# The first pair's queries made per head in all four strips, in an attention kernel on one core

**Profiler page.** How to read it: one execution, slowest core, us unless ns; L and a number is a source line. 1 busy time by engine, 2 the same in 40 slices (tenths; PEclk the granted TensorE clock), 3 DMA queues, 4 the chain that set the end, 5 groups by cost and what they waited for, 6 DMA issues and landing times. The chain is left out here.

```text
span 1124.1 us, 25089 instructions
## 1 busy us (share of the span) xinstructions
PE 1092.4 (97%) x9344; PEld 791.5 (70%) x9344; DVE 1010.4 (90%) x1773; ACT 1016.1 (90%) x1812; POOL 457.5 (41%) x368
## 2 busy tenths in 40 slices
PE   6699999999999999999999999999999999999997
PEld 5467777777777677777677777777777777766664
DVE  4789999999999999999999999999999999989995
ACT  3799999999999999999999999999999999989994
POOL 2023254452444523355432444534255442344433
PEclk9899999999999999999999999999999999999999
DMA  8996699777996689876898668987689777975444
GB/s 252 270 311 198 198 313 289 241 244 231 277 312 222 197 272 317 267 232 195 274 341 261 205 216 290 300 291 207 197 308 281 255 215 222 293 223 157 141 122 104
DMA packets 156999, 273.77 MB, mean 244 GB/s; under 512 B 16080, under 2 KB 90320, under 8 KB 156880
## 3 DMA queue, kind: packets, MB, share of 16 engines
q1 hardware_dynamic: 156880, 272.17, 77.6%
HBM read 122.16 MB, written 78.64 MB: 179 GB/s over the span
## 5 line engine op out<-in xcount | busy, mean ns | idle before, releaser
L875 DVE CUSTOM_DVE_ANT_0 neg_logits<-score,adj_log 128x1024 f32<-128x1024 f32 x512 | 616.6, 1210 | 51.1 <-PE score L577 49.6
L756 ACT ACTIVATE neg_logits<-neg_logits,neg_max 128x1024 f32<-128x1024 f32 x512 | 592.7, 1158 | 46.7 <-DVE neg_max L875 41.7
L606 PEld LDWEIGHTS ring<-ident,neg_logits 128*128 128x128 f32 x3072 | 357.8, 141 | 133.4 <-issue 74.3
L606 PE MATMUL ring<-ident,neg_logits 128*128 128x128 f32 x3072 | 450.1, 276 | 1.0 <-ACT probs_T L810 0.9
L810 ACT COPY probs_T<-ring 128x512 f32<-128x512 f32 x576 | 319.1, 584 | 28.7 <-PE ring L606 27.2
L1007 POOL TENSOR_SCALAR adj_log<-adj_log 128x1024 f32<-128x1024 f32 x64 | 177.8, 2778 | 310.3 <-DMA adj_log<-adj 310.3
L577 PE MATMUL score<-k_stack,q_early 128*128 128x512 f32 x768 | 270.1, 434 | 12.1 <-DMA q_early<-q_parts 5.4
L635 PE MATMUL attn<-probs_T,v_sb 128*32 128x256 f32 x4096 | 273.5, 385 | 0.1
L635 PEld LDWEIGHTS attn<-probs_T,v_sb 128*32 128x32 f32 x4096 | 107.5, 109 | 93.0 <-issue 48.7
L890 DVE STREAM_TRANSPOSE turned_probs<-neg_logits 128x1024 f32<-128x1024 f32 x128 | 158.5, 1238 | 2.5 <-DMA probs_T<-turned_probs 2.5
L958 DVE COPY probs_T<-ring 128x512 f32<-128x512 f32 x192 | 130.9, 682 | 27.6 <-PE ring L606 27.5
(11 more groups left out here) (63 smaller groups left out, 854.9 us busy)
## 6 DMA issues: line engine op xcount, KB each, us to landing
probs_T<-turned_probs SPq DMA_DIRECT2D x512, 128.0 KB, 3.8
adj_log<-adj SPq DMA_DIRECT2D x64, 512.0 KB, 5.8
k_parts<-proj_out SPq DMA_DIRECT2D x56, 512.0 KB, 5.6
q_parts<-proj_out SPq DMA_DIRECT2D x56, 512.0 KB, 5.7
k_stack<-k_parts SPq DMA_DIRECT2D x28, 1024.0 KB, 7.2
q_early<-q_parts SPq DMA_DIRECT2D x32, 512.0 KB, 5.6
x_raw<-xT SPq DMA_DIRECT2D x16, 512.0 KB, 6.7
q_early<-q_parts SPq DMA_DIRECT2D x32, 256.0 KB, 3.3
```

What stands on the lines that cost most here:

```text
L606: mm = nc.tensor.transpose(bank[:, k * P:(k + 1) * P], neg_logits[j % LSLOTS][:, kt * P:(kt + 1) * P], ident[:])
L756: nc.scalar.activation(neg_logits[j % LSLOTS][:], neg_logits[j % LSLOTS][:], ACT.Exp, bias=neg_max[j % LSLOTS][:], scale=-1.0, accum_out=r ...
L875: nc.vector.tensor_tensor_reduce(neg_logits[j % LSLOTS][:], score[j % 2][:], adj_log[(QT * g + t) % ADJ_SLOTS][:], -1.0, NEVER, ALU.add, A ...
```

**Old kernel.**

- median of 3 runs: 1124.75 us (1123.18 to 1125.19)
- the profiled execution: 1125.92 us, its span 1124.1 us
- busy, share of the span: PE 97%, PEld 70%, DVE 90%, ACT 90%, POOL 41%
- ScalarE: high part of 512 columns (L737) / of half an x (L724): 0.69 / 1.06 us
- VectorE: low part of 512 columns (L842) / of half an x (L829): 0.75 / 1.22 us
- key transfers within the core (L354), four for each head: from 15.63 to 41.3 us on the queue's engine

**Computes.**

```python
q = (x @ Wq.T + bq).reshape(b, n, H, DK).transpose(0, 2, 1, 3)   # k, v likewise
logits = jnp.einsum('bhqd,bhkd->bhqk', q, k) / np.sqrt(DK)
logits = logits + jnp.log(jnp.clip(adj, ADJ_MIN, None))[:, None, :, :]
attn = jax.nn.softmax(logits, axis=-1)
out = jnp.einsum('bhqk,bhkd->bhqd', attn, v)
out = out.transpose(0, 2, 1, 3).reshape(b, n, d) @ Wo.T + bo
return _layer_norm(x + out, gamma, beta)
```

**Modification.** The order of the start becomes: keys; the first pair's queries of each head, written by TensorE into all four strips at once; then the first score, values, second score, values, third score, and the projections of the first sequence's other queries. For the direct queries each head's 32 columns of Wq are repeated four times and read with a step of four (48 matmuls of 256 columns). ScalarE puts the high part in all strips and VectorE overwrites the lower two with the low part. The stores and loads of the first pair's queries are gone. Which strips hold high and low parts is swapped between q and k.

```diff
-FIRST_ORDER = ((0, 0), (1, 0), (0, 2), (0, 1), (1, 1), (0, 3), (1, 2), (1, 3))
+FIRST_KEYS = ((0, 0), (1, 0), (0, 1), (1, 1))
+FIRST_QUERIES = ((0, 2), (0, 3), (1, 2), (1, 3))
+DIRECT = (0, 4, 3, 5, 2, 1, 7, 6)
...
+        def four_times(w, c, m):
+            return w[:, c, m * P:(m + 1) * P].unsqueeze(1).broadcast_to([P, GROUPS, P])
...
+            for strip in range(GROUPS):
+                sp.dma_start(bq_head[strip * DK:(strip + 1) * DK], bq.rearrange("(d h) m -> d h m", h=QH)).then_inc(head_biases_in, 16)
...
-            place_keys(0)
-            store_first(2, 0, PAIR, first_stored[0])
...
-            load_q_early(0, 0)
...
-            load_q_early(0, 1)
...
-            load_q_late(0)
+            sp.wait_ge(proj_done, 2)
+            place_keys(0)
+            sp.wait_ge(proj_done, 4)
+            place_keys(4)
+            place_keys(3)
+            place_keys(5)
             sp.wait_ge(x_lo_ready, 1)
             load_x(x_raw, 1, 0)
...
+            def direct_queries(n):
+                m, hh = divmod(DIRECT[n], QH)
+                if n >= len(first_banks):
+                    pe.wait_ge(direct_done, n - len(first_banks) + 1)
...
+                terms = [(wp, xp, c) for c in range(DC)
+                         for wp, xp in ((wq_head_hi, x_hi), (wq_head_hi, x_lo), (wq_head_lo, x_hi))]
+                for s, (wp, xp, c) in enumerate(terms):
+                    mm = nc.tensor.matmul(first_banks[n % len(first_banks)][:, 0:PAIR], wp[:, c, m].rearrange("p s n -> p (s n)")[:, hh:GROUPS * P:QH],
+                                          xp[:, c, 0:PAIR], start=(s == 0), stop=(s == len(terms) - 1))
+                mm.then_inc(direct_ready, 1)
...
-            for j in range(AHEAD):
-                scores(0, 0, j, True)
+            pe.wait_ge(proj_done, len(FIRST_KEYS))
+            scores(0, 0, 0, True)
...
+            first_values(0)
+            first_values(1)
+            scores(0, 0, 1, True)
+            first_values(2)
+            first_values(3)
+            scores(0, 0, 2, True)
+            for n in range(len(FIRST_QUERIES)):
+                first_queries(n)
...
+            def direct_high(n):
+                head = DIRECT[n]
+                m, hh = divmod(head, QH)
+                act.wait_ge(direct_ready, n + 1)
+                nc.scalar.activation((q_early[:, head, :] if head < EARLY else q_late[:, head - EARLY, :]),
+                                     first_banks[n % len(first_banks)][:, 0:PAIR], ACT.Identity,
+                                     bias=bqs_head[:, hh, m:m + 1]).then_inc(direct_hi_done, 1)
...
-            split_x(x_raw, 1, 0)
             log_adjacency(0, 0)
             for j in range(EXP_AHEAD):
                 exponential(0, j)
+            for n, (h, o) in enumerate(FIRST_QUERIES):
+                first = 0 if h else PAIR
+                high_part(q_out[h][:, o % DC, 0, first:TOK], first_banks[n][:, 0:TOK - first],
+                          len(FIRST_KEYS) + len(FIRST_VALUES) + n + 1, o)
+            split_x(x_raw, 1, 0)
...
+            logits(0, 0)
+            first_values(0)
+            first_values(1)
+            logits(0, 1)
+            first_values(2)
+            first_values(3)
+            logits(0, 2)
+            for n, (h, o) in enumerate(FIRST_QUERIES):
+                first = 0 if h else PAIR
+                low_part(q_out[h][:, o % DC, 1, first:TOK], q_out[h][:, o % DC, 0, first:TOK],
+                         first_banks[n][:, 0:TOK - first], len(FIRST_KEYS) + n + 1, o)
             split_x(x_raw, 1, 0)
-            for j in range(AHEAD):
-                logits(0, j)
```

More of the change, by code:

```diff
@@ L144, in graph_attention @@
     v_dram = nc.dram_tensor("v_scratch", (B * N, D), F32, kind="Internal").ap()
-    q_store = q_dram.rearrange("(m r l p) t -> p m r l t", r=2, l=2, m=DC)
-    k_store = k_dram.rearrange("(m l r p) t -> p m l r t", r=2, l=2, m=DC)
+    q_store = q_dram.rearrange("(m l r p) t -> p m l r t", r=2, l=2, m=DC)
+    k_store = k_dram.rearrange("(m r l p) t -> p m r l t", r=2, l=2, m=DC)
     with ExitStack() as ctx:
@@ L158, in graph_attention @@
         bk_col = sb("bk_col", [P, DC])
+        bq_head = sb("bq_head", [P, QH, DC])
+        bqs_head = sb("bqs_head", [P, QH, DC])
         bv_row = sb("bv_row", [P, D])
@@ L174, in graph_attention @@
         x_lo = sb("x_lo", [P, DC, TOK], F32R)
+        with ExitStack() as early:
+            wq_head_hi = sb("wq_head_hi", [P, DC, QUADS, GROUPS, P], F32R, early)
+            wq_head_lo = sb("wq_head_lo", [P, DC, QUADS, GROUPS, P], F32R, early)
         turned_probs = sb("turned_probs", [P, GROUPS, len(TURNED_HEADS), KT, QT, DK])
@@ L210, in graph_attention @@
         attn = ctx.enter_context(nc.psum_tensor("attn", [P, TOK], F32))
+        first_banks = ring + [attn]
         weights_in = [sem(f"weights_in_{n}") for n in "kqv"]
@@ L218, in graph_attention @@
         w_lo_ready = sem("w_lo_ready")
+        head_hi_ready = sem("head_hi_ready")
+        head_lo_ready = sem("head_lo_ready")
         xT_loaded = [sem(f"xT_loaded{h}") for h in range(HALVES)]
@@ L224, in graph_attention @@
         proj_done = sem("proj_done")
-        first_stored = [sem(f"first_stored{m}") for m in range(DC)]
+        head_biases_in = sem("head_biases_in")
+        direct_ready = sem("direct_ready")
+        direct_hi_done = sem("direct_hi_done")
+        direct_done = sem("direct_done")
         queries_stored = sem("queries_stored")
@@ L347, in store_parts @@
                 for r in range(2):
-                    dst = k_store[:, m, :, r, tokens] if o < 2 else q_store[:, m, r, :, tokens]
+                    dst = k_store[:, m, r, :, tokens] if o < 2 else q_store[:, m, :, r, tokens]
                     sp.dma_start(dst, parts.bitcast(F32)).then_inc(sem, 16)
@@ L354, in place_keys, with store_first_queries @@
                     sp.dma_start(k_stack[strip * DK:(strip + 1) * DK, head, :].bitcast(F32),
-                                 k_first[head % QH:P:QH, head // QH, strip // 2, :].bitcast(F32)
+                                 k_first[head % QH:P:QH, head // QH, strip % 2, :].bitcast(F32)
                                  ).then_inc(k_placed[head], 16)
[L358 to L363, removed]
+            def store_first_queries(n, first):
+                h, o = FIRST_QUERIES[n]
+                sp.wait_ge(proj_done, len(FIRST_KEYS) + len(FIRST_VALUES) + n + 1)
+                store_parts(o, o % DC, slice(h * TOK + first, (h + 1) * TOK), q_out[h][:, o % DC, :, first:TOK], queries_stored)
             for n in range(QT):
                 load_adj(n)
+            sp.wait_ge(proj_done, 2)
[4 more added lines that the diff above has]
+            place_keys(5)
             sp.wait_ge(x_lo_ready, 1)
             load_x(x_raw, 1, 0)
-            sp.wait_ge(proj_done, 2)
-            place_keys(0)
-            store_first(2, 0, PAIR, first_stored[0])
[L373 to L376, removed]
-            load_q_early(0, 0)
-            place_keys(3)
-            sp.wait_ge(first_stored[1], 16 * 2)
-            load_q_early(0, 1)
-            place_keys(5)
             place_keys(2)
             place_keys(1)
-            load_q_late(0)
             place_keys(7)
             place_keys(6)
[L388 to L391, removed]
+            store_first_queries(0, PAIR)
+            store_first_queries(1, PAIR)
+            store_first_queries(2, 0)
+            store_first_queries(3, 0)
             for n in range(QT, ADJ_SLOTS):
@@ L507, in _, with channel_projection @@
         def _(pe):
-            def channel_projection(bank, hi, lo, o):
+            def channel_projection(bank, hi, lo, o, first=0):
                 w, m = o // 2, o % DC
@@ L514, in channel_projection @@
                 for s, (wp, xp, c) in enumerate(terms):
-                    mm = nc.tensor.matmul(bank, wp[w][:, c, m * P:(m + 1) * P], xp[:, c, :],
+                    mm = nc.tensor.matmul(bank, wp[w][:, c, m * P:(m + 1) * P], xp[:, c, first:TOK],
                                           start=(s == 0), stop=(s == len(terms) - 1))
@@ L532, in _ @@
             first_x = ((x_hi, x_lo), (x_hi1, x_lo1))
-            for n, (h, o) in enumerate(FIRST_ORDER):
+            for n, (h, o) in enumerate(FIRST_KEYS):
                 if n < HALVES:
@@ L536, in _, with first_values, first_queries @@
                     pe.wait_ge(x_lo_ready, h + 1)
[L538 to L555, removed]
+                    pe.wait_ge(w_hi_ready, 1)
+                    pe.wait_ge(w_lo_ready, 1)
+                channel_projection(proj[:, n, :], *first_x[h], o)
+            def direct_queries(n):
+                m, hh = divmod(DIRECT[n], QH)
+                if n >= len(first_banks):
+                    pe.wait_ge(direct_done, n - len(first_banks) + 1)
+                if n < QUADS:
+                    pe.wait_ge(head_hi_ready, DC * (m + 1))
+                    pe.wait_ge(head_lo_ready, DC * (m + 1))
+                terms = [(wp, xp, c) for c in range(DC)
```

(93 more changed lines are left out.)

**Forecast.** It took the engines as nearly full from the loop on, so a start about 2.2 us earlier (about 1 us from the fourth logits, more from the clock) would pass to the end: 1122.5 us, range 1118.8 to 1126.2.

**Effect.** Run time went up by 0.75%.

| | before | after |
|---|---|---|
| median | 1124.03 us (1123.18 to 1125.19, 4 runs) | 1133.92 us (1129.81 to 1135.32, 4 runs) |
| the profiled execution | 1125.92 us, span 1124.1 us | 1129.81 us, span 1128.0 us |
| first reciprocal of row sums, in pair 1 of 32 | 63.61 us | 64.35 us |
| last reciprocal, in pair 32 | 1107.09 us | 1110.99 us |

The ratio is 1.0075, with a 95% interval of 1.0058 to 1.0092: slower by 0.75%, 9.9 us. The traced execution is the quickest of the four; the other three took 1133.66 to 1135.32 us and left no trace, so what follows splits the 3.9 us by which the two traced spans differ; what the medians add to that stands behind the experiments.

The account below looks back on a forecast made before the run.

Parts of the forecast that it names:

- the wait that goes: Before the loop: TensorE's 5.41 us wait for the first queries to return from DRAM is removed by the change.
- the clock: TensorE, 0.59 on average between 30 and 40 us before: without a long pause, the loop's first projection runs at full clock.
- VectorE's 1.22 us of idle time: VectorE before its low part in the loop: this idle time should go, as TensorE's first projection runs at full clock.
- 48 direct matmuls for 5.5 us: TensorE at the start, after the keys: 48 added matmuls of 256 columns at 0.115 us a step take 5.5 us.
- the sum for the start: TensorE done at about 33.8 us, then 3.3 us of splits and hand-offs; fourth logits at about 37.7 to 38, before 38.90.
- the strongest way to the other side: Weights read with a step of four double the direct matmuls' step: 5.5 us added, about 1128 us; slower by over 0.2%: 0.18.
- The keys' matmuls: TensorE at the start: keys should end where 24 matmuls ended before, at 17.06 us.
- 2.2 earlier: Start in all: about 1 us from earlier fourth logits, more from the clock and VectorE's idle time, together about 2.2 us.
- a shift at the start passes to the end undiminished: From the loop on the engines are nearly full, so what is gained before the loop should reach the end undiminished.

**Why the prediction was wrong.**

It forecast 1122.5 us, a small gain, and the kernel took 1133.92.

**Right: the wait that goes, and the clock.** The queries' way through DRAM cost TensorE 5.41 us of idle time, and its granted clock was 0.59 of full speed from 30 to 40 us. Afterwards TensorE is busy without a gap from its first matmul through 40 us, at a clock of 1.00 from 20 to 40 us, the first score comes 6.9 us earlier (26.90 against 33.80), and VectorE's 1.22 us of idle time before the first low part in the loop are gone.

**Wrong: 48 direct matmuls for 5.5 us.** This term of the sum for the start was mis-sized. It took the step of a 256-column matmul, the time from one to the next, 0.115 us, from the value projections, whose weights lie side by side. The direct matmuls read their 128 weight columns with a step of four elements; the weight load takes 329 ns in place of 190, and the step is 0.233 us. They took 11.1 us (15.81 to 26.90). With the weights laid side by side the step measured 0.12 us and the load 191 ns. The prediction named a doubled step as the strongest way to the other side and had its size right, 5.5 us, but gave it the lesser chance. The Trainium skill, in "SBUF — State Buffer", section "Door 1: The DMA port swizzle", says that SBUF is read in lines of 16 bytes and that each access to a new line pays a penalty; a step of four fp32 elements opens a new line with every weight, and the trace agrees in so far as the load takes 329 ns in place of 190; no run here tells the lines from another effect of the step. The page also has it that fp32 can be strided for free as far as 4 elements; read as a step of four, that does not hold here, and the measurement decides.

The keys' matmuls, put at 17.06 us by the forecast, ended at 15.8, as TensorE began 0.66 us earlier (x landed at 5.54 and not at 6.19) and the clock rose to 2.4 GHz at 12.8 us and not at 14.7; that was luck, as no step of the forecast has it. So the start came out 0.74 us later than before, at the first reciprocal of row sums (64.35 against 63.61), and not 2.2 earlier. In two other traces with the old start that reciprocal came at 62.4, so the start costs 0.7 to 2.0 us.

**Wrong: that a shift at the start passes to the end undiminished.** From 0.74 us the lateness grew to 3.90 in the traced execution, and of the 9.9 us between the medians an estimated 9.2 arose behind the start (if the untraced executions started like the traced one). This is the larger part of the loss, and its main cause is where the instruction fetches fall: the 94 instructions that TensorE's program gained move its instruction fetches, one 16,384-byte packet for every 256 instructions, against the transfers in the loop. At the end of each sequence, new keys, queries and regrouped probabilities fill the transfer engines (a share of 1.0 and more for some 20 us), and TensorE needs the third key load about 17 us after the second is issued. In the traces of the two kernels and six variants, with 56 such ends, a fetch started 2.5 to 3.0 us after the second load's issue in 17; there that load landed after 6.9 to 7.4 us, and the third 16.4 to 19.5 us after the second's issue, median 17.9. At the other 39 these were 5.5 to 6.4 us, and 13.8 to 17.2, median 15.9. The kernel before has this meeting at one end of seven, the changed kernel at four.

That the fetches do it, and not another part of the change, was shown both ways. The kernel before with nothing but 94 instructions without work on TensorE's queue, waits for what is already done, had the meeting at four ends and lost 5.2 us in the loop. The changed kernel with 162 of them, 256 more instructions in all than before and so fetches as before, had it at one end and lost 1.0 us in the loop in place of 3.2. By the medians, less what the traces show for the start, these losses are an estimated 6.2 us and 2.2 in place of 9.2. The swapped layout of the parts alone measured 1125.42 us, ratio 1.0006 (0.9994 to 1.0019): no cause. The waits themselves cost 5 to 11 us at the start, so no total of these runs shows a kernel freed of the loss.

The Trainium skill, in "Runtime: NRT & Kernel Launch", section "Instruction fetch mechanics", states that an engine's program is refilled in blocks of 16 KiB, 256 instructions, over a transfer queue of the sequencer's own, and that the cost of crossing to a new block is mostly hidden. The size agrees with the packets here. Hidden it is for TensorE's matmuls, which in the loop of neither kernel, from 42 us on, stand idle on their own issue by the trace, but not for the data transfers that are under way: at the third end the load that it meets lands 1.5 us later, after 7.2 and not 5.7 us.

**Open.** Three executions of the changed kernel took some 4 us more than the traced one; that they lost it at the same ends was not seen. Their granted clock was 0.996 to 0.997 on average and the traced one's 0.999, an estimated 2.3 to 3.4 us of full-speed work over 1132 us. With the direct weights laid side by side, three waits of 2.2 to 2.4 us for keys each came with a fall of the clock to 1.2 GHz for 3.4 us; whether the same happened here is not on record. Ahead of the first projection in the loop TensorE stood idle 1.23 us (at 41.43), and what ended that is not shown. Why one packet on the queue delays the load by more than its own 0.9 us is not shown either.

**What to carry to other kernels.**

Price a matmul by a row with the same weight access as well as the same shape: a step in the weight columns can double it. Where transfers fill the engines for a stretch and a consumer has 1 us to spare, instructions added to TensorE's program ahead of it can move an instruction fetch into that stretch; look for instruction packets in the queues there before blaming the code that was changed. To separate the two, compare landmarks at the start and at the end of the loop, and add instructions without work.

**What the runs showed of the hardware.**

An instruction fetch of 16 KB, 1.2% of the transfer engines' time over 5 us, put off the landing of a 1 MB load from 5.7 to 7.2 us when the engines were full. Waits that are already met are not free on TensorE's queue: 162 instructions of two such waits each put off its first matmul from 7.97 to 18.65 us, and by the trace they follow each other every 0.11 us.
